# A weight split taken off GpSimd, and a feed-forward that opens with two tiles and multiplies high parts first

## What was changed

Before the first row: the low part of chunk 1 moves from GpSimd to VectorE, in two halves around a small reciprocal of the norm. VectorE's arithmetic on the modulation columns and chunk 2's low part move ahead of the rotary steps, and ScalarE copies chunk 2 one place earlier. Four DMA issues that stack the low keys move from SyncE's queue to ScalarE's. GpSimd's expansion of the queries waits for the stacked queries alone, no longer for the keys too. In every row: each product issues both matmuls with the high input first and waits for the low input only before the third; the feed-forward takes base and first variant of two tiles in the beginning, in another order of steps on all engines; each of the first product copies waits for one stacked tile instead of a pair.

```diff
-    steps = [(0, 0), (1, 0), (0, 1), (0, 2)]
-    for m in range(1, FT):
+    steps = [(0, 0), (1, 0), (0, 1), (1, 1), (0, 2), (2, 0), (1, 2)]
+    for m in range(2, FT):
...
@@ GpSimd
-                    half_stacked(pool, row, half, ahead)
+                    tile = stacked[2 * half]
+                    pool.wait_ge(tile.sem, tile.count(row, PARTS * GQ * 16, ahead))
...
-            pool.wait_ge(chunk_hi[1].sem, 1)
-            nc.gpsimd.tensor_tensor(w_lo[:, cols], stages[1][:, 0:width], w_hi[:, cols].bitcast(F32), ALU.subtract)\
-                .then_inc(chunk_lo[1].sem, 1)
@@ ScalarE, the feed-forward
                 copy_pick(0)
                 copy_pick(1)
...
+                product_high(0)
+                lora_high(0)
+                lora_high(1)
+                copy_pick(2)
+                copy_pick(3)
                 gate_silu(1)
+                gate_silu(2)
+
+                act.wait_ge(lora_lo.sem, lora_lo.count(row, 2))
+                lora_high(2)
+                lora_high(3)
+                gate_silu(3)
+                product_high(1)
+                product_high(2)
@@ ScalarE, before the first row
             chunk_high(3)
+            chunk_high(2)
             copy_qk(0, 0, 0)
             copy_qk(0, 1, 0)
-            chunk_high(2)
...
             rope_high(0, 2, 0)
+
+            act.wait_ge(rope_lo.sem, 2)
+            stack_parts(nc.scalar, 1, (1,))
@@ VectorE, the feed-forward
+                lora_input(0)
+                lora_input(1)
+                lora_low(0)
+                ff_low(0)
+                lora_low(1)
                 ff_product(1)
...
+                lora_input(2)
+                lora_input(3)
+                ff_product(2)
+                lora_low(2)
+                lora_low(3)
@@ VectorE, before the first row
             chunk_low(0)
+            chunk_low_part(1, first_half)
             inverse(front, 0, 1, 0)
+            chunk_low_part(1, second_half)
             front_rms(0, 0)
             other_columns_copied()
             chunk_low(5)
             chunk_low(3)
+            other_columns()
+            chunk_low(2)
             dve.wait_ge(trig_loaded.sem, 16)
             rope_sin(0, 0, 0)
...
             unit_max(0, 1, 0)
-            other_columns()
-            chunk_low(2)
             chunk_low(LATE_CHUNK)
@@ TensorE, every normed product (those of down alike)
+                    if high_ready is not None:
+                        high_ready(kt)
+                    nc.tensor.matmul(to, wl[:, at], n_hi[:, kt, :], start=kt == 0, stop=False)
+                    nc.tensor.matmul(to, wh[:, at], n_hi[:, kt, :], start=False, stop=False)
+                    if low_ready is not None:
+                        low_ready(kt)
+                    last = nc.tensor.matmul(to, wh[:, at], n_lo[:, kt, :], start=False, stop=kt == KT - 1)
@@ TensorE, the feed-forward
                 lora(0, 1)
+                lora(1, 1)
 
                 pe.wait_ge(pick_copied.sem, pick_copied.count(row, 4))
-                pe.wait_ge(lora_in.sem, lora_in.count(row, 4))
                 down(0, 0)
                 lora(0, 2)
-                for m in range(1, FT - 1):
+                down(1, 0)
+                down(0, 1)
+                base(2)
+                down(0, 2)
+                lora(1, 2)
+                for m in range(2, FT - 1):
```

More of the change, by code:

```diff
@@ L124, in ff_steps, with down_steps @@
 def ff_steps():
-    steps = [(0, 0), (1, 0), (0, 1), (0, 2)]
-    for m in range(1, FT):
+    steps = [(0, 0), (1, 0), (0, 1), (1, 1), (0, 2), (2, 0), (1, 2)]
+    for m in range(2, FT):
         steps += [(m, 1)] + ([(m + 1, 0)] if m + 1 < FT else []) + [(m, 2)]
     return steps
+def down_steps():
+    return [(0, 0), (1, 0), (0, 1), (0, 2)] + [step for m in range(1, FT - 1) for step in ((m, 1), (m, 2), (m + 1, 0))]
 FF_STEPS = ff_steps()
-FF_USED = [VARIANTS * m + v + 1 for m, v in FF_STEPS]
+FF_USED = [down_steps().index(step) + 1 for step in FF_STEPS[:-2]]
 class Signal:
@@ L376, in one_places, with tile_stacked @@
             return bass.AP(whole.tensor, whole.offset, [whole.ap[0], [step, GQ], [1, HD]])
+        def tile_stacked(engine, row, i, ahead):
+            engine.wait_ge(stacked[i].sem, stacked[i].count(row, PARTS * GQ * 16, ahead))
         def half_stacked(engine, row, half, ahead):
@@ L485, in _ @@
             stack_parts(sp, 1, (0,))
-            sp.wait_ge(rope_lo.sem, 2)
-            stack_parts(sp, 1, (1,))
             sp.wait_ge(chunk_lo[2].sem, 1)
@@ L608, in _ @@
             nc.gpsimd.memset(one_places(), 1.0).then_inc(ones_set.sem, 1)
-            at, width = CHUNKS[1]
-            cols = slice(TAIL + at, TAIL + at + width)
-            pool.wait_ge(chunk_hi[1].sem, 1)
-            nc.gpsimd.tensor_tensor(w_lo[:, cols], stages[1][:, 0:width], w_hi[:, cols].bitcast(F32), ALU.subtract)\
-                .then_inc(chunk_lo[1].sem, 1)
             pool.wait_ge(trig_loaded.sem, 16)
@@ L815, in product_high @@
                             act.wait_ge(lora_lo.sem, lora_lo.count(row, 4))
-                        if j % 2 == 0 and not last:
-                            half_stacked(act, row, j // 2, 1)
+                        if not last:
+                            tile_stacked(act, row, j, 1)
                     nc.scalar.copy(ff_hl[j % 4][0][0:width], pair_tmp[j % 2][0:width]).then_inc(ff_hi.sem, 1)
@@ L827, in row_steps, with lora_high @@
                 act.wait_ge(rest.n_lo_ready.sem, rest.n_lo_ready.count(row, 2 * KT))
+                def lora_high(i):
+                    act.wait_ge(lora_in.sem, lora_in.count(row, i + 1))
+                    nc.scalar.copy(lora_hl[i][0], lora_tmp[i]).then_inc(lora_hi.sem, 1)
                 copy_pick(0)
                 copy_pick(1)
[L830 to L838, removed]
-                gate_silu(1)
-                for n in range(2, len(FF_STEPS)):
-                    if n == len(FF_STEPS) - 2:
+                product_high(0)
[3 more added lines that the diff above has]
+                copy_pick(3)
+                gate_silu(1)
+                gate_silu(2)
[5 more added lines that the diff above has]
+                product_high(2)
+                for n in range(4, len(FF_STEPS)):
+                    if n in (5, len(FF_STEPS) - 2):
                         product_high(n - 1)
@@ L877, in _ @@
             rope_high(0, 2, 0)
+            act.wait_ge(rope_lo.sem, 2)
+            stack_parts(nc.scalar, 1, (1,))
             copy_v(0, 1, 0)
             high_parts(1)
+            max_to_rows(0, 0, 0)
             high_parts(0)
-            max_to_rows(0, 0, 0)
             rope_high(0, 3, 0)
@@ L956, in chunk_low, with chunk_low_part @@
                                         ALU.subtract).then_inc(chunk_lo[c].sem, 1)
+            def chunk_low_part(c, part):
+                dve.wait_ge(chunk_hi[c].sem, 1)
+                at = TAIL + CHUNKS[c][0]
+                cols = slice(at + part.start, at + part.stop)
+                last = nc.vector.tensor_tensor(w_lo[:, cols], stages[c][:, part], w_hi[:, cols].bitcast(F32),
+                                               ALU.subtract)
+                if part.stop == CHUNKS[c][1]:
+                    last.then_inc(chunk_lo[c].sem, 1)
             def centre(norm, row, ahead, to, src):
@@ L1243, in row_steps @@
                 ff_product(0)
[L1244 to L1253, removed]
-                ff_product(1)
-                for n in range(2, len(FF_STEPS)):
-                    if 2 < n < len(FF_STEPS) - 1:
+                lora_input(0)
[3 more added lines that the diff above has]
+                lora_low(1)
+                ff_product(1)
+                if not is_last:
+                    tile_stacked(dve, row, 1, 1)
+                lora_input(2)
[3 more added lines that the diff above has]
+                lora_low(3)
+                for n in range(3, len(FF_STEPS)):
+                    if n < len(FF_STEPS) - 1 and n != 6:
                         ff_low(n - 2)
-                    if n == len(FF_STEPS) - 2:
+                    if n in (5, len(FF_STEPS) - 2):
                         ff_low(n - 1)
@@ L1289, in _ @@
             chunk_low(0)
+            first_half, second_half = [slice(k * 2 * S, (k + 1) * 2 * S) for k in range(2)]
+            chunk_low_part(1, first_half)
             inverse(front, 0, 1, 0)
+            chunk_low_part(1, second_half)
             front_rms(0, 0)
@@ L1318, in _, with normed @@
         def _(pe):
[L1319 to L1326, removed]
-                for kt in range(KT):
[L1329 to L1332, removed]
+            def normed(w, width, cols, to, high_ready=None, low_ready=None):
+                wh, wl = w
+                for kt in range(KT):
+                    at = slice(kt * width + cols.start, kt * width + cols.stop)
+                    if high_ready is not None:
[5 more added lines that the diff above has]
```

(65 more changed lines are left out.)

## What the kernel has to compute

```python
h = _layernorm(x) * (1 + ca) + sa
x = x + ga * attn_and_mlp(h)            # rmsnorm, qkv, rope, softmax, w_o, silu-gated MLP
h = _layernorm(x) * (1 + cb) + sb
gate, up = h @ Wg.T, h @ Wu.T
base = silu(gate) * up @ Wd.T
for e in range(8):                      # weight we is 0 but for the two best experts
    g = gate + h @ Ag[e].T @ Bg[e].T * 2
    u = up + h @ Au[e].T @ Bu[e].T * 2
    base += (silu(g) * u) @ Ad[e].T @ Bd[e].T * 2 * we[e]
x = x + gb * base
```

## Baseline

| | before |
|---|---|
| median of 3 runs | 701.7 us (701.15 to 702.63) |
| the profiled execution's own time | 703.69 us |
| its span in the trace | 701.9 us |
| TensorE busy | 632.5 us (90%) |
| VectorE busy | 414.0 us (59%) |
| ScalarE busy | 323.8 us (46%) |
| GpSimd busy | 203.4 us (29%) |
| share of the chain that ended last: PE, DVE, ACT | 71%, 9%, 8% |
| first two slices (0 to 35 us), PE busy tenths | 4, 7 |

### Profiler output for the unedited kernel

One profiled execution on the slowest core, in us unless ns is written; L12 is line 12 of the kernel. 1 busy time (PEld: TensorE's weight loads), 2 busy tenths in 40 slices (PEclk: granted clock), 3 DMA queues, 4 the chain that ended last, 5 costly groups with the idle time before them and its releaser, 6 DMA issues.

```text
span 701.9 us, 14551 instructions
## 1 busy us (share of the span) xinstructions
PE 632.5 (90%) x5784; PEld 422.6 (60%) x5784; DVE 414.0 (59%) x616; ACT 323.8 (46%) x476; POOL 203.4 (29%) x269
## 2 busy tenths in 40 slices
PE   4777998989999998999999998999899999869996
PEld 2643656667774655757674556657686565637772
DVE  3778553668556564469557554379646764438453
ACT  5453366256343366337342547336543444425341
POOL 2359550033014652033004763014001773000000
PEclk8586999999999999999999999999999999988997
DMA  8633100024011100005002200005102100000000
GB/s 327 207 90 96 60 2 2 1 54 129 1 33 59 62 2 2 2 23 143 15 8 54 92 2 2 1 5 137 41 1 60 62 2 3 1 0 1 1 1 30
DMA packets 16260, 31.77 MB, mean 45 GB/s; under 512 B 5060, under 2 KB 5828, under 8 KB 16068
## 3 DMA queue, kind: packets, MB, share of 16 engines
q1 hardware_dynamic: 14472, 27.46, 13.0%
q0 software_dynamic: 1536, 3.15, 1.6%
q10 hardware_dynamic: 192, 0.26, 0.2%
HBM read 12.99 MB, written 2.10 MB: 21 GB/s over the span
## 4 chain that ended last, share of the span: by engine, by line
PE 71%; DVE 9%; ACT 8%; issue 6%; SPq 4%; DMA 2%; DVEq 0%; ACTq 0%
PE bank L1322 9%; PE bank L1324 8%; PE bank L1323 8%; PE bank L1514 8%; PE bank L1430 7%; SPq L391 4%; PE bank L1579 4%; PE bank L1458 3%; PE bank L1659 3%; PE bank L1466 3%; PE bank L1492 3%; PE bank L1661 2%; PE bank L1660 2%; PE bank L1344 2%; ACT tile_f L753 2%
## 5 line engine op out<-in xcount | busy, mean ns | idle before, releaser
L1049 DVE TENSOR_REDUCE neg_max<-bank 128x8 f32<-128x1024 f32 x64 | 77.6, 1222 | 55.4 <-PE bank L1458 55.3
L1239 DVE TENSOR_TENSOR arena<-arena,bank 128x512 f32<-128x512 f32 (+1 forms) x72 | 49.1, 687 | 80.7 <-ACT arena L803 80.2
L1322 PE MATMUL bank<-n_hi,w_lo 128*128 128x512 f32 x200 | 86.5, 433 | 9.3 <-DVE n_lo L1103 6.0
L803 ACT ACTIVATE arena<-bank 128x512 f32<-128x512 f32 (+1 forms) x72 | 42.5, 596 | 102.3 <-PE bank L1661 53.8
L1430 PE MATMUL bank<-mask 128*128 128x512 bf16 x256 | 80.3, 397 | 6.5 <-ACT tile_f L753 3.6
L1323 PE MATMUL bank<-n_lo,w_hi 128*128 128x512 f32 x200 | 80.6, 403 | 0.0
L1324 PE MATMUL bank<-n_hi,w_hi 128*128 128x512 f32 x200 | 80.6, 403 | 0.0
L753 ACT ACTIVATE tile_f<-bank 128x1024 f32<-128x1024 f32 x64 | 64.0, 1023 | 32.7 <-PE bank L1492 32.5
L534 POOL TENSOR_TENSOR k_wide<-n_lo,head_of 128x512 fp32r<-128x512 f32 x31 | 34.8, 1125 | 129.7 <-DMA n_lo<-k_st 126.4
L554 POOL TENSOR_SCALAR arena_r<-q_st,const 100x512 fp32r<-100x512 f32 x96 | 65.0, 695 | 0.0
L508 POOL TENSOR_TENSOR tile_f<-tile_f,const 128x512 f32<-128x512 f32 x16 | 23.0, 1446 | 132.4 <-ACT tile_f L685 132.4
(11 more groups left out here) (167 smaller groups left out, 1202.5 us busy)
## 6 DMA issues: line engine op xcount, KB each, us to landing
q_st<-arena_r SPq DMA_DIRECT2D x96, 64.0 KB, 2.0
k_st<-arena_r POOLq DMA_DIRECT2D x48, 64.0 KB, 2.4
k_st<-arena_r SPq DMA_DIRECT2D x44, 64.0 KB, 2.0
h_next<-in_x SPq DMA_DIRECT2D x4, 512.0 KB, 3.8
tile_f<-in_x SPq DMA_DIRECT2D x4, 512.0 KB, 4.7
out<-arena SPq DMA_DIRECT2D x4, 512.0 KB, 3.4
n_lo<-k_st SPq DMA_DIRECT2D x24, 64.0 KB, 2.0
n_hi<-q_st SPq DMA_DIRECT2D x24, 64.0 KB, 2.0
```

The costliest lines, as they stand in the source:

```text
L1049: nc.vector.tensor_reduce(neg_max[:, 2 * a:2 * a + 2, MROW:KS], slot(("s1", n)).rearrange("p a (h s) -> p a h s", s=P), AX_X, ALU.max, neg ...
L1239: nc.vector.tensor_tensor(pair_tmp[n % 2][0:width], silu_out[n % 2][0:width], up, ALU.mult)\
L1322: nc.tensor.matmul(to, wl[rows, w_cols], ah[rows], start=start, stop=False)
```

## A guess before measuring

TensorE was taken to bound the rows, and the chain through VectorE the first 65 us. 701.7 - 5.5 - 8.4 = 687.8 us; with some small gains lost to the next wait, 689 us, range 682 to 696.

## Measured

New time over old: 0.9822, so faster.

The kernel now takes 688.78 us (median, 688.72 to 689.79), against 702.16 us for the kernel before on the same chip. The ratio is 0.9822, with a 95% interval of 0.9806 to 0.9837. The profiled execution has a span of 686.9 us (before 701.9 us), and that difference of 15.0 us can be followed stretch by stretch. It is more than the 13.4 us between the medians, as the profiled execution of the kernel before, at 703.69 us, was one of its longer ones. The bounds are the starts of three matmul groups of TensorE that stand in every row: the output projection, the MLP's down projection, and the last matmuls into the row's output.

A forecast was written before the change was run, and what follows sets the result against it.

The forecast's parts named there:

- the front: The first 65 us, where the chain through VectorE bounds: a net gain of 5.5 us was forecast.
- small gains that the next wait takes: Whole kernel: some small gains are lost to the next wait, so 689 us was predicted instead of the summed 687.8 us.
- the new order of the feed-forward's steps: Feed-forward's opening in each row: the second tile's base product fills TensorE's idle 1.22 and 0.63 us, about 1.3 us a row.
- waiting for low parts at the third matmul only: Normed products and feed-forward's end in each row: hides part of the subtraction, perhaps 0.8 us a row.
- The MLP's opening: In each row: it lost 6.0 us in four rows, of which some 0.45 us a row comes back.
- the 8.4 us term: The four rows: feed-forward's opening and later waits for low parts, 4 x 2.1 = 8.4 us.
- Chunk 1 off GpSimd: Before the first row: without GpSimd's split, the norm's second reciprocal should come about 2.2 us earlier.
- given back: Before the first row: modulation columns and chunk 2 precede rotary, so rotary starts about when it did, losing much of 2.2 us.
- the 5.5 us that the two later waits should return: Before 65 us: the query expansion's wait for keys and TensorE's wait for VectorE both go, net 5.5 us.
- The query expansion: Before 65 us: it waits 3.68 us for key DMAs it doesn't need; removing that is worth about 2.5 us.
- the 4.18 us that TensorE stood for VectorE: Before 65 us: TensorE waits while VectorE is still at the columns and chunk 2; this wait goes.
- The rival: Rotary delayed several us by GpSimd's cosine products, ScalarE holding each feed-forward 2 us: near 706 us; chance of slower 0.05.

## Review

### Why the prediction was right, with two terms off

The forecast was 689 us and the kernel took 688.78 us. It stood on two terms, 5.5 us in the first 65 us (the front) and 8.4 us in the four rows, less 1.2 us for small gains that the next wait takes. The time did go out of TensorE's pauses, as forecast, but neither term had its size: the rows gave about 10.7 us and the front 1.5 to 2.7 us (by the ratios to the kernel before, or by the medians). The two misses run in opposite directions, and that they cancel to 0.2 us is luck.

**The main cause: pauses of TensorE in the rows.** With the old code of all other engines before the first row put back, and TensorE's own products left as changed, the kernel still took 691.12 us against 701.86 us: the rows alone give 10.7 us of the 13.4 us between the medians. In the traces TensorE's busy time hardly moved (632.5 to 629.7 us), while its idle time fell by 12.2 us. The idle time before the first matmuls of normed products fell from 9.3 to 3.0 us, and in the opening of the first row's feed-forward two pauses of 1.22 and 0.63 us went, for a new one of 0.74 us. In rows 1 to 3, the stretch from the MLP's down projection to the last matmuls of the row went from 263.77 to 256.59 us, 2.4 us a row.

**What the forecast had of it, and missed.** It gave the new order of the feed-forward's steps 1.3 us a row for filling pauses in the feed-forward's opening, and waiting for low parts at the third matmul only 0.8 us a row. The order alone, in an otherwise unchanged kernel, gained 6.9 us (695.01 against 701.86 us), which is 1.7 us a row. High parts first alone gained 6.5 us (695.38 us), twice what was forecast for it. The MLP's opening was sized well: 79.52 to 77.72 us over four rows, 0.45 us a row. The step that failed is the size of the 8.4 us term, and in it the 0.8 us a row for high parts first: what it brings outside the MLP's opening was set too low. One of the two pauses counted for the order, 0.60 to 0.63 us in each row, was a wait for the low part of a down product's input, which either part of the change removes. That makes 2.45 us in four rows, close to the 2.6 us by which the two parts alone exceed the 10.7 us that they bring together. With the new order kept and the down products put back to low part first, the kernel took 689.82 us, a ratio within 0.0002 of the full change's. A shorter pause ahead of it (0.35 us in the first row), before the first down product, was no such wait: the low part had been ready for 1.3 us, and the matmul began 0.1 us after VectorE's products of the second expert's input ended.

**Chunk 1 off GpSimd** was right as a mechanism: the split of chunk 0 fell from 5.70 to 1.82 us, and the norm's second reciprocal came at 20.07 us instead of 21.83 us, 1.8 us earlier where 2.2 us were forecast (2.1 us, counted from the norm's first reciprocal at 12.84 us, before 12.46 us). That this would be given back was right too: the rotary steps began at 34.37 us, 1.06 us later than the 33.31 us of before, since the modulation columns and chunk 2 now stand ahead of them.

**The failed step in the front was the 5.5 us that the two later waits should return.** The query expansion, rid of the wait for the keys, began 1.1 us earlier (48.64 against 49.77 us), not 2.5 us: the next wait, for VectorE's last rotary step, ended it. And the 4.18 us that TensorE stood for VectorE at 60 to 64 us did go, but the matmul behind it started only 1.2 us earlier. The rows show two things that took the rest. TensorE's granted clock was 0.50 in the kernel after from 50 to 60 us, which is 1.2 GHz (before 0.68), so the work ahead of that matmul took longer. And the last weight split now ran beside GpSimd's key expansion, which took 2.87 us instead of 1.04 us; what that collision costs by itself no run shows. With the columns and chunk 2 put back to their late place, the expansion took 1.04 us again, TensorE again stood 4.56 us for VectorE, and the kernel took 688.05 us, no slower than the full change. So moving them early brought nothing that the timings show.

The first output projection starts at 108.36 us in the kernel after, and at 108.14 us in the kernel whose only difference lies in the later down products. In four kernels with the old front (one of them the kernel before, two with high parts first in TensorE's products there) it starts at 109.74 to 112.16 us. By the timings the front is worth 1.5 to 2.7 us. With chunk 1 alone put back on GpSimd it starts at 110.03 us, and with the columns and chunk 2 late at 108.00 us, so the traces point to chunk 1 as what carries the gain. The timings do not settle it: chunk 1 put back on GpSimd gave 690.87 us, with runs from 687.75 to 691.76 us. The four DMA issues moved to ScalarE and the shorter wait of the query expansion were never tried alone.

**The rival** forecast, that rotary delayed by GpSimd's cosine products and ScalarE holding up each feed-forward would end near 706 us, didn't come true. Its first half did in small: rotary began 1.06 us late, and of the small column steps ahead of it two took 1.18 and 1.12 us beside GpSimd's cosine products, where their like took 0.17 us once those had ended. A new pause of 0.74 us did appear in rows 1 to 3 before the first expert matmuls, for VectorE's low part of their input. Both are contained in the measured time.

### What to carry to other kernels

When a product is made of a high and a low part, let all that needs only the high part go first, and wait for the low part at the last matmul; when the order of work is changed as well, count each pause once, by the wait that ended it, since both changes may fill the same one. A pause that disappears is worth its length only if what precedes it doesn't slow down: look up the granted clock of the stretch and what the freed engine will now run beside. Before a difference of 2 us in a start-up phase is given to a change, compare two executions of the same code there.

### What the runs showed of the hardware

The same instructions up to the first output projection took 112.16 us in one profiled execution and 109.74 us in another, with a granted clock of 0.67 against 1.00 over 60 to 70 us, after a pause of TensorE of 4.18 us in the one and 2.72 us in the other. A low part's subtraction of 1,600 columns took 5.70 us beside a GpSimd subtraction (in the kernel before, and again with chunk 1 put back on GpSimd) and 1.82 us without it; where VectorE's subtraction began first (51.15 us) it was GpSimd's expansion that stretched, from 1.04 to 2.87 us.
